# A decoder layer on one core: the fifth projection tile of a mixer pair between the two products of y

**Profile.** One profiled execution on the slowest core, in us unless ns is written; L12 is line 12 of the kernel. 1 busy time (PEld: TensorE's weight loads), 2 busy tenths in 40 slices (PEclk: granted clock), 3 DMA queues, 4 the chain that ended last, 5 costly groups with the idle time before them and its releaser, 6 DMA issues. The chain is left out here.

```text
span 2831.4 us, 59331 instructions
## 1 busy us (share of the span) xinstructions
PE 2571.1 (91%) x18708; PEld 1610.8 (57%) x18708; DVE 2203.0 (78%) x4523; ACT 1726.0 (61%) x2298; POOL 983.0 (35%) x1185
## 2 busy tenths in 40 slices
PE   3999999999999999899899999838999999999974
PEld 1655565565565556466466466427677666766742
DVE  7886886887887887788788688544888878878875
ACT  6664665575566566466366466252777767767753
POOL 1222222222123222122222222202566656656654
PEclk9999999999999999999999999959999999999997
DMA  7010111111101111111111101070000000000000
GB/s 248 34 45 32 61 34 34 58 44 31 61 33 42 50 45 42 51 34 38 54 45 34 43 34 45 30 284 12 13 24 24 16 24 24 16 28 20 16 12 15
DMA packets 58420, 129.51 MB, mean 46 GB/s; under 512 B 7520, under 2 KB 8672, under 8 KB 57312
## 3 DMA queue, kind: packets, MB, share of 16 engines
q1 hardware_dynamic: 58208, 126.70, 13.1%
HBM read 109.38 MB, written 17.30 MB: 45 GB/s over the span
## 5 line engine op out<-in xcount | busy, mean ns | idle before, releaser
L737 DVE SCALAR_TENSOR_TENSOR m_xbc<-m_raw,m_cw,m_xbc 128x512 f32<-128x512 f32 x960 | 701.6, 747 | 161.1 <-ACT m_xbc L575 78.4
L155 PE MATMUL m_pj<-m_xhi,m_whi 128*128 128x512 f16 x1536 | 589.6, 384 | 21.6 <-DVE m_wlo L716 15.5
L155 PE MATMUL m_pj<-m_xlo,m_whi 128*128 128x512 f16 x1536 | 588.0, 383 | 0.0
L155 PE MATMUL m_pj<-m_xhi,m_wlo 128*128 128x512 f16 x1536 | 586.8, 382 | 0.0
L295 POOL COPY m_tails<-m_raw 128x3 f32 (+1 forms) x320 | 110.9, 347 | 595.1 <-ACT m_xbc L575 584.6
L574 ACT ACTIVATE m_raw<-m_pj 128x512 f32<-128x512 f32 x320 | 190.3, 595 | 206.7 <-PE m_pj L155 202.4
L581 ACT ACTIVATE m_xbc<-m_xbc 128x512 f32<-128x512 f32 x320 | 201.6, 630 | 186.2 <-DVE m_xbc L737 185.2
L155 PEld LDWEIGHTS m_pj<-m_xhi,m_whi 128*128 (+1 forms) x1536 | 155.2, 101 | 189.5 <-issue 18.6
L155 PEld LDWEIGHTS m_pj<-m_xhi,m_wlo 128*128 (+1 forms) x1536 | 151.7, 99 | 185.4 <-issue 7.2
L575 ACT ACTIVATE m_xbc<-m_pj,m_cb,m_cw 128x512 f32<-128x512 f32 x320 | 247.1, 772 | 0.0
L155 PEld LDWEIGHTS m_pj<-m_xlo,m_whi 128*128 (+1 forms) x1536 | 151.8, 99 | 152.3 <-issue 5.0
(11 more groups left out here) (255 smaller groups left out, 5758.4 us busy)
## 6 DMA issues: line engine op xcount, KB each, us to landing
m_cumB<-cums SPq DMA_DIRECT2D x64, 512.0 KB, 3.9
m_bn<-ecums SPq DMA_DIRECT2D x128, 128.0 KB, 2.9
m_xin<-in_x SPq DMA_DIRECT2D x8, 1024.0 KB, 6.8
m_decG<-in_x SPq DMA_DIRECT2D x8, 1024.0 KB, 5.3
a_big<-x SPq DMA_DIRECT2D x32, 256.0 KB, 2.6
out<-a_ob SPq DMA_DIRECT2D x32, 256.0 KB, 2.0
m_ybuf<-in_winT SPq DMA_DIRECT2D x6, 1024.0 KB, 5.4
m_xbc<-in_winT SPq DMA_DIRECT2D x6, 1024.0 KB, 6.3
```

The source lines that it names most:

```text
L155: mm = eng.matmul(out, a(k), b(k), start=(k == 0 and a is (xhi_ if swap else whi_) and b is (whi_ if swap else xhi_)), stop=(k == n - 1 an ...
L737: dve.scalar_tensor_tensor(out=acc, in0=raw[slot][:, k:k + T], scalar=cw[:, bass.ds(ch, 1), k], in1=acc, op0=ALU.mult, op1=ALU.add).then_i ...
```

**Starting point.**

| | us |
|---|---|
| time, median of 3 | 2833.44 (2832.93 to 2835.77) |
| the profiled execution | 2833.14, its span 2831.4 |
| busy in the span: PE | 2571.1 (91%) |
| DVE | 2203.0 (78%) |
| ACT | 1726.0 (61%) |
| POOL | 983.0 (35%) |
| granted clock of TensorE, mean | 0.963 |

**Reference program.**

```
u = rmsnorm(x);  z, xbc, dt_raw = split(u @ in_proj_w.T)        # z 1024, xbc 5120, dt 16 columns
xbc = silu(causal_conv4(xbc));  X, B, C = split(xbc)             # 16 heads: X 64, B 128, C 128 each
dt = softplus(dt_raw + dt_bias);  cum = cumsum(dt * -exp(A_log)) # in chunks of 128 rows
Y_intra = ((C @ B.T) * decay * dt) @ X                           # within a chunk
S       = (B * exp(cum_last - cum) * dt).T @ X                   # what a chunk adds to the state
H_next  = exp(cum_last) * H + S                                  # carried from chunk to chunk
Y_inter = (C * exp(cum)) @ H                                     # from the state before the chunk
y = rmsnorm((Y_intra + Y_inter + D * X) * silu(z)) @ out_proj_w.T
x = layernorm(x + (x + y))
```

**Patch.** In `body` on TensorE, `fill(4)` stands between the inner product (psY) and the wait for the carried states, instead of behind the carried product (psI). The same matmuls are made; only their order changes, in all 64 passes, the last pair of each block (where `fill(4)` is the gate tile z4) among them. The other engines' programs are the same.

```diff
                                        GM[:, h, c * P:(c + 1) * P], start=True, stop=True)
                 mm.then_inc(S["y_full"], 1)
 
+                fill(4)
                 pe.wait_ge(S["h"], it * 8 + 6)
                 pe.wait_ge(S["hc0"], it + 1)
                 for c in range(NC):
                     for h in range(2):
                         mm = pe.matmul(psI[h * HD:(h + 1) * HD, c * P:(c + 1) * P], hc[:, c, h * HD:(h + 1) * HD], feat(3 + h, c),
                                        start=True, stop=True)
                 mm.then_inc(S["yi_full"], 1)
-                fill(4)
```

**Effect.** Slower: a run takes 0.77% more time than it did.

| | before | after |
|---|---|---|
| time, median of 4 runs each | 2833.18 us (2831.13 to 2835.77) | 2855.40 us (2853.62 to 2856.48) |
| ratio | | 1.0077, 95% interval 1.0060 to 1.0095 |
| span of the profiled execution | 2831.4 us | 2853.4 us |
| POOL busy | 983.0 us | 991.1 us |
| granted clock, mean | 0.963 | 0.955 |

The kernel is 22.2 us slower (2855.40 - 2833.18), 0.8%. The forecast was slower by 7.6 us, so the direction held, the size did not, and the time lies outside the range.

A forecast was written before the change was run, and what follows sets the result against it. Pairs inside a block were taken as bound by a loop outside TensorE (0 us gained), block ends by the chain behind yi (+7.6 us): 2833.4 + 7.6 = 2841.0 us, range 2831.5 to 2846.0.

The forecast's parts named there:

- filling the wait for the carried states: Mid-block, TensorE ahead of psI: 0.28 us in 7 of 8 pairs, at most 15.7 us; none of it was expected back.
- the wait ahead of the score product: Mid-block, TensorE's 0.32 us for the Silu of the fifth tile: claimed to grow by what the carried-states wait loses.
- second stop: Mid-block, TensorE's 0.32 us ahead of the score product, waiting for the Silu of the pair's fifth tile.
- the carried product ends ahead of yi: Mid-block: behind a tile of about 2.5 us it ends near 1022.1, before yi at 1022.54, so no loss.
- the earlier end of the gate tile: At a block's end: claimed to save nothing, as the first square then waits for VectorE.
- the term that was mis-sized: At a block's end: later yi delays squares and sums, and TensorE, by 0.9 to 1.0 us x 8 blocks, +7.6 us.
- The first half: At a block's end: yi moves +2.6 us, the first square from 1124.75 to about 1125.6.
- The second half: At a block's end: the first GpSimd sum stays 1.39 us behind the square, moving from 1126.14 to about 1127.0.
- the delay passed on in full: At a block's end: TensorE waits for the last sum, so the whole 0.9 to 1.0 us a block reaches it.

**Why the direction was right and the size wrong.**

**The main cause.** With the fifth tile ahead of the carried product only in the last pair of each block, 8 of 64 passes, the kernel took 2854.42 us; with it only in the other 56, 2832.55 us; with it everywhere, 2855.40; before, 2833.18. The loss is made at the ends of the eight blocks. There VectorE has no convolutions of a next pair to do and already waits for the carried product (0.22 us before, 3.07 after), so a gate tile ahead of that product delays yi by 2.85 us. Behind yi, VectorE's gate products, ScalarE's squares and GpSimd's sums of them follow one on another, and TensorE waits for the last sum: its product over that sum comes 2.48 us later behind the pair's xD in the block that is shown, and 20.1 us later in the sum of all eight. 1.1 of the 2.48 us are a hold-up of VectorE's second gate product beside GpSimd's sum of xD and yi: with that sum cut short the product over the sum of squares came 1.39 us late and not 2.48.

**Inside a block: no gain, as forecast.** The forecast was that filling the wait for the carried states (0.28 us, at most 15.7 us in all) returns nothing, as the loop over tile 2, convolutions, xD, yi and GpSimd's sum sets the period, and that the wait ahead of the score product grows by what is filled. The seven periods of one block took 139.62 us before and 139.57 after. The weight loads of the score product waited 0.52 us instead of 0.32, and its first matmul began 0.40 us behind the last one of the tile before it, where it had been 0.22. When GpSimd copied the head of the fifth tile ahead of its sum, which shortens the loop, the same reordering took those periods from 138.65 to 137.08 us.

The forecast read the 0.32 us as a second stop of TensorE, and that was too simple: it was idle time of the weight loads, under the matmuls of the tile before. The score product and the product behind it, first in the kernel before, with that wait, then with the head copied first, without it:

```profile
1008.32 2.05 PE L420 MATMUL m_sc<-m_xbc 128*128 128x128 f32 x16
1010.20 1.90 PE L426 MATMUL m_tp<-m_xw,m_bn 128*128 128x64 f32 x16
```

```profile
1007.45 1.95 PE L420 MATMUL m_sc<-m_xbc 128*128 128x128 f32 x16
1009.23 1.90 PE L426 MATMUL m_tp<-m_xw,m_bn 128*128 128x64 f32 x16
```

The tile ahead of it began 2.59 us before it in both (at 1005.73 and at 1004.86). The score product itself, up to the next product, took 1.88 us with the wait and 1.78 without: the wait cost 0.1 us. The whole period became shorter by 0.14 us a pair (139.62 to 138.65 over seven), so taking the loop's wait away gave 9 us and not the 17 that were expected from 0.3 us a pair.

**Also forecast, and seen:** the carried product ends ahead of yi in the middle of a block (VectorE has no idle time before yi), and the earlier end of the gate tile saves nothing: its Silu ran at 1132.33, and the first square waited 1.86 us longer, for VectorE.

**At a block's end: the term that was mis-sized.** It was forecast as 0.9 to 1.0 us a block, 7.6 us in all, by this step: the first square moves from 4.05 to 4.9 us behind xD, the first sum of squares follows it by the same 1.39 us as before, and TensorE gets the whole of that delay. The steps as written add up to 0.86 us (first sum from 1126.14 to 1127.0). Measured were 2.48 us in the block that is shown and 20.1 us in all eight. The first half nearly held: the first square came 5.14 us behind xD, 1.09 us later. The second half failed: the first sum came 2.60 us behind the first square (1134.78 to 1137.38), because the second square had to wait 1.08 us for VectorE's second gate product. Timeline of VectorE and of GpSimd after the change, in the stretch of that product (L900 is the gate product, L302 the sum of xD and yi):

```profile
1134.67 1.79 DVE L900 TENSOR_TENSOR m_ybuf<-m_ybuf,m_xbc 128x512 f32<-128x512 f32 x1
```

```profile
1134.23 1.68 POOL L302 TENSOR_TENSOR m_ybuf<-m_xD,m_yi 128x512 f32<-128x512 f32 x1 [9.08 <-DVE m_yi L997]
```

It takes 1.79 us where the first one takes 0.68, and ends at 1136.46, 0.55 us behind the end of GpSimd's sum of xD and yi (1134.23 to 1135.91). With that sum cut to 8 of 512 columns the first sum of squares came 1.10 us earlier and the kernel took 2846.71 us, 8.7 us less. The same cut in the kernel before did not change the time beyond its interval (2832.57 against 2834.59 us, ratio 0.9985 to 1.0004). The hold-up had been there too, in the first two gate products (before):

```profile
1122.28 2.38 DVE L900 TENSOR_TENSOR m_ybuf<-m_ybuf,m_xbc 128x512 f32<-128x512 f32 x2
```

It was over at 1124.66, before ScalarE was done with the Silu of z4 and the first square (1124.75 to 1125.37). The forecast took a distance of 1.39 us from a place where ScalarE set it and used it where VectorE does. From the first sum of squares (2.30 us later) to TensorE's product the delay passed on in full, as forecast, and grew by 0.18 us.

The Trainium skill, SBUF — State Buffer, section "SBUF: two separate sides", says that VectorE and GpSimd share a port pair as an exclusive lock: whichever instruction starts first holds it to its end, and a VectorE operation with two SBUF inputs needs it against a GpSimd operation that reads SBUF. By that rule a gate product (two SBUF inputs) that meets GpSimd's sum waits out its end and then takes its own 0.6 us; the trace agrees: the sum ends at 1135.91, and the product 0.55 us later.

**What is left of the 22.2 us.** 20.1 us stand ahead of TensorE's product over the sums, of which the hold-up beside GpSimd's sum accounts for 8.7. The other 2 us are not traced to a cause. In the two profiled executions they lie 0.7 us ahead of the first block's first xD, 0.3 us in the seven stretches from that product to the next block's first xD, and 0.9 us behind the last block's product. Single stretches differ by more: that of block 5 took 66.18 us at a granted clock of 0.95 before and 68.80 us at 0.90 after. But it took 68.59 us at 0.90 also with the new order in pairs 1 to 7 alone, a kernel that lost nothing, and other blocks were up to 1.0 us faster there, so this is not an effect of the change that these runs show.

**What to carry to other kernels.**

When a piece of filler work moves ahead of a product, look at every place where that code runs: the loop body with plenty of work on the consumer, and the last pass, where the consumer stands idle and what no other wait hides goes into the chain that ends the block. A distance between two steps may be reused in a forecast only if the same engine still ends the wait; if another one does, what had been hidden under the old wait must be costed. An idle row of the weight loads is not a stop of TensorE unless the matmul row has idle time too, or the distance between the matmuls' starts shows it.

**What the runs showed of the hardware.**

- VectorE's product of two SBUF tensors (128x512) took 0.68 us when it began ahead of GpSimd's sum of the same size, and 1.79 us when it began during it; GpSimd's sum took 1.68 us beside these products and 1.30 us in the middle of a block. At 8 columns GpSimd's sum took 0.58 us, the product that had been held up 0.69 us, and the five gate products 4.17 us instead of 5.27.
- Filling the wait between the inner and the carried product gave nearly all of it, once the loop was shortened: from the inner product's start to the next pair's transposes took 5.00 us in the old order (1016.24 to 1021.24) and 4.75 us in the new one (1011.00 to 1015.75), 0.25 us less for a wait of 0.28 us.
